# Graph network block: one row in eleven selected by TensorE with one-hot matmuls, the others gathered by GpSimd

## The edit

B is split into three bf16 parts whose sum is the float32 value: ScalarE rounds, VectorE subtracts, once, after B is stored. From the third iteration on, the last step of slots 1, 2 and 3 is not gathered. For these three steps (384 edges) the source indices ("names") are loaded as one row, broadcast over the partitions by a matmul, and copied to SBUF by ScalarE. For each of the 49 node tiles a one-hot of 128 x 384 in bf16 is made: 5 of every 7 by ScalarE (Abs of name minus node, then Relu of one minus that, over all five at once), 2 of every 7 by VectorE (is_equal). TensorE multiplies the three parts of the tile by it (147 matmuls of 384 columns per iteration, summed in PSUM), ScalarE copies the result, and three transposes bring the rows back to their partitions in PSUM, from where VectorE's maximum reads them. VectorE makes its one-hots for the next iteration between the counting one-hots and the maxima of each slot.

Besides, GpSimd's loop is written out and takes its indices from the index table directly, so ScalarE's index copies go; the stores of the running rows move from ScalarE's queue to SyncE's; several buffers share memory. The counting of a slot runs among the selection matmuls of the iteration two later.

```diff
+FIRST = 2
+ON_PE = 3
+BY_ACT, BY_DVE = 5, 2
+DVE_SPLIT = [(0, 4), (4, 8), (8, 11), (11, 14)]
...
             def gather(i, s, signals):
-                pool.wait_ge(idx_ready[s], i + 1)
-
-                if later(i):
+                if i:
                     pool.wait_ge(max_done[s], i)
                 pool.nop(nofuse=True)
-                for j in range(CHUNK):
+                k0 = i * (SLOTS * CHUNK) + s * CHUNK
+                for j in range(CHUNK if i < FIRST or s < SLOTS - ON_PE else CHUNK - 1):
                     pool.indirect_dma_start(
                         gat[:, s, j, :], None, B_rows,
-                        bass.IndirectOffsetOnAxis(ap=idx[:, s, j:j + 1], axis=0)).then_inc(signals[j], 16)
+                        bass.IndirectOffsetOnAxis(ap=src_t[:, k0 + j:k0 + j + 1], axis=0)).then_inc(signals[j], 16)
...
+            def split1(g):
+                ts = slice(g * GROUP, (g + 1) * GROUP)
+                act.activation(B_parts[0][:, ts, :], AB[:, ts, 0:D], ACT.Copy).then_inc(part1_ready, 1)
+            def split2(g):
+                ts = slice(g * GROUP, (g + 1) * GROUP)
+                act.wait_ge(rest_ready, g + 1)
+                act.activation(B_parts[1][:, ts, :], rest[g % 2], ACT.Copy).then_inc(part2_ready, 1)
...
+            def take_picked(i, q):
+                act.wait_ge(picked[q], turn_of(i, q))
+                act.activation(gT, pGT[q], ACT.Copy).then_inc(gT_ready, 1)
+            def one_hots(i, q, p):
+                n = (i - FIRST) * (NT // PERIOD) + p
+                r = (q * (NT // PERIOD) + p) % 2
+                if since(i, FIRST + 1) or p > 1:
+                    act.wait_ge(oh_act_used, n - 1)
+                for k in range(BY_ACT):
+                    t = p * PERIOD + k
+                    ins = act.activation(oh_act[r][:, k, :], names_sb, ACT.Abs, bias=node_neg[:, t:t + 1])
+                ins.then_inc(oh_far, 1)
+                act.wait_ge(oh_far, n + 1)
+                act.activation(oh_act[r], oh_act[r], ACT.Relu, bias=ones[:, 0:1], scale=-1.0
+                               ).then_inc(oh_act_ready, 1)
+            for i, q in pe_loops(act):
+                act.wait_ge(names_ready, i - FIRST + 1)
+                if since(i, FIRST + 1):
+                    act.wait_ge(oh_dve_ready, (i - FIRST) * (NT // PERIOD * BY_DVE))
+                act.activation(names_sb, names[q], ACT.Copy).then_inc(names_taken, 1)
+                act.wait_ge(names_taken, i - FIRST + 1)
+                for p in range(NT // PERIOD):
+                    one_hots(i, q, p)
+                    if p == 0 and since(i, FIRST + 1):
+                        take_picked(i - 1, 1 - q)
...
+            for i, q in pe_loops(pe):
+                if since(i, FIRST + 2):
+                    pe.wait_ge(gT_ready, i - FIRST - 1)
+                for t in range(NT):
+                    p, k = divmod(t, PERIOD)
+                    n = (i - FIRST) * (NT // PERIOD) + p
+                    if k == 0:
+                        pe.wait_ge(oh_act_ready, n + 1)
+                    elif k >= BY_ACT:
+                        pe.wait_ge(oh_dve_ready, n * BY_DVE + k - BY_ACT + 1)
...
+                    for part in range(3):
+                        mm = pe.matmul(pGT[q], B_parts[part][:, t, :], hot,
+                                       start=(t == 0 and part == 0), stop=(t == NT - 1 and part == 2))
...
+                    if t < SLOTS:
+                        histogram(i - FIRST, t)
+                    if t == 2 * PERIOD and since(i, FIRST + 1):
+                        turn_picked(i - 1, 1 - q)
+                    if t == 5 * PERIOD and not (isinstance(i, int) and i == LOOPS - 1):
+                        broadcast_names(i + 1, 1 - q)
...
+            def split_rest(g):
+                ts = slice(g * GROUP, (g + 1) * GROUP)
...
+                dve.tensor_tensor(rest[g % 2], AB[:, ts, 0:D], B_parts[0][:, ts, :], ALU.subtract
+                                  ).then_inc(rest_ready, 1)
+            def split3(g):
+                ts = slice(g * GROUP, (g + 1) * GROUP)
+                dve.wait_ge(part2_ready, g + 1)
+                dve.tensor_tensor(B_parts[2][:, ts, :], rest[g % 2], B_parts[1][:, ts, :], ALU.subtract
+                                  ).then_inc(parts_ready, 1)
...
+            def one_hots(i, q, lo, hi):
+                used = NT // PERIOD * BY_DVE - 1
+                for m in range(lo, hi):
+                    p, k = divmod(m, BY_DVE)
+                    t = p * PERIOD + BY_ACT + k
+                    if m < 2 * BY_DVE - 1:
+                        if since(i, FIRST + 1):
+                            dve.wait_ge(oh_dve_used, (i - FIRST) * used + m - 2 * BY_DVE + 2)
+                    else:
+                        dve.wait_ge(oh_dve_used, (i - FIRST) * used + max(m - 2 * BY_DVE + 1, 1))
+                    dve.tensor_scalar(oh_dve[(q * (used + 1) + m) % (2 * BY_DVE)], names_sb, node_col[:, t:t + 1],
+                                      None, ALU.is_equal).then_inc(oh_dve_ready, 1)
...
                     ALU.is_equal).then_inc(onehots[s], 1)
+                if since(i, FIRST - 1) and not (isinstance(i, int) and i == LOOPS - 1):
+                    if s == 0:
+                        dve.wait_ge(names_taken, i - FIRST + 2)
+                    one_hots(i + 1, 1 - q, *DVE_SPLIT[s])
...
+                    rows = gat[:, s, j, :]
+                    if on_pe and j == CHUNK - 1:
+                        rows = pG[q][:, (s - 1) * P:s * P]
+                        dve.wait_ge(pe_gathered[q], turn_of(i, q))
...
                         out=to[:, 0:D], in0=was[:, 0:D], scalar=drop[:, bass.ds(k0 + j, 1)],
-                        in1=gat[:, s, j, :], op0=ALU.add, op1=ALU.max)
+                        in1=rows, op0=ALU.add, op1=ALU.max)
```

More of the change, by code:

```diff
@@ L103, in gnn_block @@
         part_f = sb("part_f", [P, 1])
-        w0 = sb("w0", [P, 2 * D])
-        w0T = sb("w0T", [P, 2 * D])
+        w0_both = sb("w0_both", [P, 4 * D])
+        w0, w0T = w0_both[:, 0:2 * D], w0_both[:, 2 * D:4 * D]
         w1 = sb("w1", [P, 3, D])
@@ L121, in gnn_block @@
         src_t = sb("src_t", [P, STEPS], I32)
-        dst_t = sb("dst_t", [P, STEPS], I32)
-        tmp_i = sb("tmp_i", [P, STEPS], I32)
-        dst_f = sb("dst_f", [P, STEPS])
+        edges = sb("edges", [P, 14 * 3 * P // 2])
+        dst_f = edges[:, 0:STEPS]
+        dst_t = edges[:, STEPS:2 * STEPS].bitcast(I32)
+        tmp_i = edges[:, 2 * STEPS:3 * STEPS].bitcast(I32)
         keep = sb("keep", [P, STEPS])
@@ L153, in gnn_block @@
         nmr = sb("nmr", [P, NT])
-        H = sb("H", [P, GROUP, D])
-        hT = sb("hT", [P, GROUP, P])
+        tiles4 = sb("tiles4", [P, 4 * GROUP * D])
+        H, hT, z, smT = (
+            tiles4[:, GROUP * D * m:GROUP * D * (m + 1)].rearrange("p (j d) -> p j d", j=GROUP) for m in range(4))
         count = sb("count", [P, NT])
@@ L173, in gnn_block @@
             for m in range(3))
-        idx = sb("idx", [P, SLOTS, CHUNK], I32)
         oh_lo = sb("oh_lo", [P, SLOTS, CHUNK, P], BF16)
         oh_hi = sb("oh_hi", [P, SLOTS, CHUNK, NT], BF16)
-        z = sb("z", [P, GROUP, D])
-        smT = sb("smT", [P, GROUP, P])
+        PE_TILES = STEPS // CHUNK
+        B_parts = [tiles4[:, 0:NT * D // 2].bitcast(BF16).rearrange("p (t d) -> p t d", t=NT),
+                   AB[:, :, D // 2:D].bitcast(BF16), AB[:, :, 0:D // 2].bitcast(BF16)]
+        rest = [edges[:, GROUP * D * m:GROUP * D * (m + 1)].rearrange("p (j d) -> p j d", j=GROUP) for m in range(2)]
+        EPICK = ON_PE * P
+        one_hot = edges[:].bitcast(BF16).rearrange("p (r e) -> p r e", e=EPICK)
+        oh_act = [one_hot[:, BY_ACT * r:BY_ACT * (r + 1), :] for r in range(2)]
+        oh_dve = [one_hot[:, 2 * BY_ACT + r, :] for r in range(2 * BY_DVE)]
+        PERIOD = BY_ACT + BY_DVE
+        assert NT == PERIOD * (NT // PERIOD) and (NT // PERIOD) * BY_DVE == DVE_SPLIT[-1][1]
+        names_row = sb("names_row", [1, EPICK])
+        names_sb = w0_both[:, 0:EPICK]
+        spare = tiles4[:, NT * D // 2:4 * GROUP * D]
+        pe_src = spare[:, 0:PE_TILES]
+        pe_srcT = spare[0:PE_TILES, PE_TILES:PE_TILES + P]
+        node_col = spare[:, PE_TILES + P:PE_TILES + P + NT]
+        node_neg = spare[:, PE_TILES + P + NT:PE_TILES + P + 2 * NT]
+        node_i = sb("node_i", [P, NT], I32)
+        gT = b3_f[:, 0:EPICK]
         pT = psum("pT", [P, 2, 512])
@@ L184, in gnn_block @@
         iota_f = pO[:, 3 * P:4 * P]
+        pGT = [pM[:, q, 0:EPICK] for q in range(2)]
+        pG = [pM[:, 2 + q, 0:EPICK] for q in range(2)]
+        names = [pT[:, q, 0:EPICK] for q in range(2)]
         x_in = [sem(f"x_in{g}") for g in range(NG)]
@@ L229, in gnn_block @@
         hist_done = sem("hist_done")
+        node_ready = sem("node_ready")
+        pe_src_picked = sem("pe_src_picked")
+        pe_src_turned = sem("pe_src_turned")
+        pe_src_set = sem("pe_src_set")
+        pe_names_out = sem("pe_names_out")
```

(199 more changed lines are left out.)

44 lines of the change are left out of this document (17 added, 27 removed).

## The program it belongs to

```python
h = relu(layernorm(x))
# layer 0: W splits in two, so msg = A[dst] + B[src], with A and B one row per node
msg = concat([h[dst], h[src] - h[dst]]) @ W.T + b
x = x + relu(segment_max(msg, dst))
# layer 1: sums of the edge attributes, then three dense layers
h = relu(layernorm(x))
agg = segment_sum(edge_attr, dst)
t = relu(concat([h, agg, u[0]]) @ W1 + b1)
x = x + relu(t @ W2 + b2) @ W3 + b3
```

## The kernel as it stood

| what | value |
|---|---|
| median of three runs | 1210.59 us |
| the profiled execution, its own time | 1207.57 us |
| its span in the trace | 1205.8 us |
| TensorE busy | 150.9 us (13%) |
| VectorE busy | 709.3 us (59%) |
| ScalarE busy | 98.2 us (8%) |
| GpSimd busy | 883.9 us (73%) |
| chain that ended last | GpSimd 69%, issue 24% |
| granted TensorE clock, 0 to 60 us / 120 to 1120 us | 0.94 / 0.50 |
| TensorE busy, 0 to 60 us / 120 to 400 us | 33.8 us / 13.9 us |
| eight matmuls of the counting, at 606.4 us | 0.51 us |

### One profiled run, no edit

One profiled execution on the slowest core, in us unless ns is written; L12 is line 12 of the kernel. 1 busy time (PEld: TensorE's weight loads), 2 busy tenths in 40 slices (PEclk: granted clock), 3 DMA queues, 4 the chain that ended last, 5 costly groups with the idle time before them and its releaser, 6 DMA issues.

```text
span 1205.8 us, 11494 instructions
## 1 busy us (share of the span) xinstructions
PE 150.9 (13%) x1383; PEld 111.4 (9%) x1387; DVE 709.3 (59%) x2220; ACT 98.2 (8%) x308; POOL 883.9 (73%) x906
## 2 busy tenths in 40 slices
PE   6400000000000000000000000000000000000388
PEld 6300000000000000000000000000000000000255
DVE  7665565555645666456655565555555655556475
ACT  4400000000000000000000000000000000000275
POOL 4677777777777777777777777777777777776672
PEclk9855555555555555555555555555555555555599
DMA  7556565666666665666566656756565666664253
GB/s 203 153 161 208 192 211 206 209 208 207 209 208 207 209 208 196 218 211 208 180 210 234 209 164 213 244 175 208 192 241 173 208 208 208 208 207 178 79 150 102
DMA packets 82209, 235.92 MB, mean 196 GB/s; under 512 B 20433, under 2 KB 40273, under 8 KB 69010
## 3 DMA queue, kind: packets, MB, share of 16 engines
q10 hardware_dynamic: 15408, 109.19, 21.8%
q1 hardware_dynamic: 37714, 65.30, 20.6%
q0 software_dynamic: 29072, 61.27, 16.7%
HBM read 120.08 MB, written 115.60 MB: 195 GB/s over the span
## 4 chain that ended last, share of the span: by engine, by line
POOL 69%; issue 24%; PE 2%; DMA 2%; DVE 1%; SPq 1%; POOLq 1%; ACT 0%; ACTq 0%; DVEq 0%
POOL ring L406 66%; POOL ring L438 3%; SPq L326 1%; DVE stats L758 0%; PE pO L712 0%; POOLq L404 0%; PE pM L690 0%; PE pH L700 0%; PE pM L691 0%; DMA w<-L_gnn_W_dram 0%; DMA ring<-B_rows,idx 0%; DMA ring<-run_rows,end_i 0%; DMA B_rows<-AB 0%; DMA fix<-run_rows,fix_i 0%; DMA run_rows<-fix,fix_i 0%
## 5 line engine op out<-in xcount | busy, mean ns | idle before, releaser
L406 POOL DMA_INDIRECT ring<-B_rows,idx x832 | 819.8, 985 | 265.2 <-issue 253.3
L884 DVE SCALAR_TENSOR_TENSOR ring<-ring,drop 128x128 f32<-128x128 f32 x832 | 287.6, 346 | 432.2 <-DMA ring<-B_rows,idx 431.4
L896 DVE SCALAR_TENSOR_TENSOR ring<-ring,keep 128x128 f32<-128x128 f32 x832 | 286.4, 344 | 0.0
L644 PE MATMUL pH<-oh_hi,oh_lo 128*128 128x49 bf16 x832 | 53.5, 219 | 1005.3 <-DVE oh_hi L863 1005.3
L644 PEld LDWEIGHTS pH<-oh_hi,oh_lo 128*128 128x128 bf16 x832 | 39.7, 117 | 1019.2 <-DVE oh_hi L863 1019.2
L859 DVE TENSOR_TENSOR oh_lo<-pO,lo_b 128x1024 bf16<-128x1024 f32 x104 | 126.6, 1217 | 4.7 <-issue 4.7
L502 ACT ACTIVATE idx<-src_t 128x8 int32 (+1 forms) x100 | 20.9, 209 | 1004.2 <-DVE ring L896 1004.2
L438 POOL DMA_INDIRECT ring<-run_rows,end_i x49 | 48.1, 981 | 16.9 <-issue 14.6
L863 DVE TENSOR_TENSOR oh_hi<-pO,hi_b 128x392 bf16<-128x392 f32 x104 | 57.6, 554 | 0.0
L616 PE MATMUL pM<-w0T,AB 128*128 128x128 f32 x196 | 25.7, 285 | 5.2 <-ACT AB L462 4.8
L616 PEld LDWEIGHTS pM<-w0T,AB 128*128 128x128 f32 x196 | 23.8, 198 | 7.1 <-ACT AB L462 6.0
(11 more groups left out here) (119 smaller groups left out, 187.5 us busy)
## 6 DMA issues: line engine op xcount, KB each, us to landing
run_rows<-ring ACTq DMA_DIRECT2D x103, 1024.0 KB, 6.6
ring<-edge_attr_dram SPq DMA_DIRECT2D x104, 448.0 KB
ring<-B_rows,idx POOLq DMA_INDIRECT x832, 2.5
ring<-edge_attr_dram SPq DMA_DIRECT2D x104, 60.0 KB
X<-x_dram SPq DMA_DIRECT2D x6, 448.0 KB, 6.6
B_rows<-AB SPq DMA_DIRECT2D x7, 256.0 KB, 2.8
out_dram<-ring SPq DMA_DIRECT2D x7, 256.0 KB, 2.8
B_rows<-AB SPq DMA_DIRECT2D x7, 192.0 KB, 3.0
```

The costliest lines, as they stand in the source:

```text
L406: pool.indirect_dma_start(gat[:, s, j, :], None, B_rows, bass.IndirectOffsetOnAxis(ap=idx[:, s, j:j + 1], axis=0)).then_inc(signals[j], 16)
L644: mm = pe.matmul(pH[:, 0:NT], oh_lo[:, s, j, :], oh_hi[:, s, j, :], start=False, stop=False, skip_group_check=True)
L884: ins = dve.scalar_tensor_tensor(out=to[:, 0:D], in0=was[:, 0:D], scalar=drop[:, bass.ds(k0 + j, 1)], in1=gat[:, s, j, :], op0=ALU.add, op ...
L896: ins = dve.scalar_tensor_tensor(out=to[:, D:2 * D], in0=was[:, D:2 * D], scalar=keep[:, bass.ds(k0 + j, 1)], in1=att[:, s, j, :], op0=ALU ...
```

## Expected

The prediction took GpSimd's gather issue to bound the edge loop: 1210 - 93 (gathers dropped) + 30 (gathers stretched by VectorE's added work) + 8 (split at the start) = 1155 us, range 1112 to 1205; faster 0.83, same 0.04, slower 0.13.

## Measured

Run time went down by 4.6%.

The kernel with the change takes 1154.16 us (median of four runs, 1152.89 to 1156.34), against 1210.28 us (1208.87 to 1211.15) for the kernel before beside it. The ratio is 0.9543, with a 95% interval of 0.9531 to 0.9555. The profiled execution took 1153.59 us with a span of 1151.9 us. The forecast was 1155 us, 1112 to 1205.

The account below looks back on a forecast made before the run.

Parts of the forecast that it names:

- GpSimd bounds the loop before and after: Edge loop: 832 gathers issued without waiting, 1.29 us apiece, 1073 us in all; VectorE, TensorE and ScalarE have slack.
- The saving: GpSimd's gather path: 3 of 32 gathers dropped in 24 of 26 iterations, 72 x 1.29 = 93 us off.
- the other engines would hold up: Edge loop, per iteration: ScalarE gets 34 us, about 35 with copies, below GpSimd's 37.4; VectorE 4.6 on top of about 25.
- The feared slower side, TensorE at half clock: Selection matmuls: clock stays at 0.5, 48 us per iteration instead of 41.3, about 1370 us; slower in all 0.13.
- the 30 us that were to be given back: Edge loop: VectorE's 4.6 us more SBUF work meets three to four gathers per iteration, 0.35 us each, about 30 us.
- the price of 0.35 us: Edge loop: stretch of each gather that meets VectorE's added work; rows cited: 1.34 us beside short casts, 0.94 undisturbed.
- The 8 us for the split of B: Start of the kernel: the split's 14 subtractions hold gathers for perhaps 8 us.
- the sum of 38 us to give back: Whole kernel: 30 us from gathers stretched by VectorE's added work plus 8 us from the split, set against 93 us saved.

## Looking back

### Why the forecast came out right, and which of its terms were wrong

The main cause of the result: the time is GpSimd's, which issues one gather after the other, and 72 of 832 gathers are gone. With 75 gathers left out of the old kernel and nothing put in their place, the time fell from 1209.34 to 1117.99 us, 1.22 us per gather; so 72 are worth 88 us, or 90 without the 2.5 us by which the gathers left there grew longer. About 35 us come back because the 760 that are left take 1035 ns instead of 985, and 56 us remain (1210.28 to 1154.16). The change also writes out GpSimd's loop and moves the stores to another queue. These parts were not tried alone, but they leave little to explain: GpSimd's gathers are busy for 33.0 us less and idle before them for 22.7 us less, 55.7 us together, and the two profiled executions differ by 54.0 us.

Below, the stretch is what gathers take beyond 0.94 us each, the length of an undisturbed one. In place of the gathers left out, TensorE picks rows with one-hots: matrices that mark where the source index of an edge (its name) equals a node's number. Updates are the instructions by which VectorE makes the running maximum and the running sum. Most of VectorE's iterations run in a hardware loop; the others are written out, instruction by instruction.

- That GpSimd bounds the loop before and after was right: but for 2.1 us, and 11.2 us once ahead of the first, its gathers wait for nothing but their own issue.
- The saving was put at 93 us, 72 x 1.29. That holds by its own count, since it takes a gather with its stretch; counted by the run without such gathers it is 88 to 90.
- That the other engines would hold up was right. ScalarE's Abs and Relu took (441.3 + 318.4) / 24 = 31.7 us per iteration, forecast 34. VectorE's one-hots took 122.4 / 24 = 5.1 us, forecast 4.6.
- The feared slower side, TensorE at half clock, did not come: the granted clock was 0.92 to 0.94 of full speed from 120 to 800 us, where it had been 0.50 with the small counting matmuls alone, and 0.86 in the last stretch of the loop.
- The step that failed is the 30 us that were to be given back because VectorE's new one-hots meet three to four gathers per iteration and cost each 0.35 us. More gathers meet a one-hot than that: 124 start during one or up to 0.3 us ahead of it between 130 and 1040 us, about five per iteration. But each loses only 0.09 us on average. In the 20 iterations that stay in the hardware loop the stretch grew by 9.6 us, from 16.3 to 25.9. With the names for VectorE's one-hots read from PSUM instead of SBUF it was 16.0 us, and the kernel took 1140.82 us, 13.3 less.
- The row nearest to the price of 0.35 us was misread. The gather of 1.34 us in the old trace, 0.40 us longer than an undisturbed one, was put down to short casts. It starts 0.16 us behind an instruction with two inputs in SBUF, and the cast at 51.20 us had ended 0.66 us before it; a one-hot has one such input beside its column of node numbers.

```profile
52.13 0.69 DVE L838 TENSOR_TENSOR b_f<-b_f,b_part 128x512 f32<-128x512 f32 x1
52.29 1.34 POOL L406 DMA_INDIRECT ring<-B_rows,idx  x1 [0.30 <-issue]
```

- In place of the missing 20 us stood something that the forecast had not seen: the change writes out four more of VectorE's iterations (1, 2, 3 and 24 of 26). There a gather that starts at a bad moment is held through a run of updates and takes 2 to 4 us. The stretch of these four grew by 18.4 us, from 4.4 to 22.8. Writing out the same iterations in the old kernel, with nothing else of the change, made it 20.9 us slower (1230.27). Putting two of them back into the loop made the changed kernel 10.2 us faster (1143.94). The old trace showed it already: of its eight gathers of 2 us or more, seven lie under updates of its two written-out iterations, 0 and 25; the eighth is the one of 6.82 us under a long add, ahead of the loop.
- The 8 us for the split of B into three bf16 parts at the start were too many for the split: the gathers that meet its subtractions lose 3.5 us together, as in the lines below. Iteration 0 has 7.1 us more stretch all the same (18.6, 11.6 before), because three gathers held under its written-out updates lose 8.5 us instead of 4.1. VectorE comes to these updates later, at 77 us, and makes the first three slots of them without a pause; that this lengthens the holds was not tried alone.

```profile
63.99 1.09 DVE L1037 TENSOR_TENSOR AB<-edges,AB 128x896 bf16<-128x896 f32 x1
64.14 1.75 POOL L500 DMA_INDIRECT ring<-B_rows,src_t  x1 [0.30 <-issue]
65.18 1.09 DVE L1031 TENSOR_TENSOR edges<-AB,tiles 128x896 f32<-128x896 f32 x1
...
83.67 4.25 POOL L500 DMA_INDIRECT ring<-B_rows,src_t  x1 [0.30 <-issue]
```

So the sum of 38 us to give back met the 35 measured, but by luck: the one-hots cost a third of what was forecast, the split under half, and the form of VectorE's code, which the sum did not have, made up for them.

The Trainium skill ("SBUF — State Buffer", "Who interferes with whom") says that a VectorE instruction with two inputs in SBUF contends with a GpSimd instruction that reads SBUF, that a tensor_scalar can do so too where it runs in a mode that uses two ports, and that one with at most one SBUF input outside these modes does not. The trace agrees on which instructions slow a gather. In the hardware loop of the changed kernel, between 230 and 960 us, gathers that start under an update with both inputs in SBUF take 1.00 us on average, and under an update with its row in PSUM 0.94; under one-hots from SBUF they take 1.04 us, and with the names in PSUM 0.94. No run shows in which mode the one-hots ran.

### What to carry to other kernels

Where GpSimd's indirect DMAs set the pace, look at the length of single gathers, not only at their mean: of the 19 of 2 us and more in the changed kernel, 18 lie under runs of VectorE instructions with two SBUF inputs in written-out code, and one under a single long one. Write out (peel) as few iterations of such a loop as the waits need: four more cost the old kernel 20.9 us, and two fewer gave the changed one 10.2 us back. Give VectorE's filler work an operand in PSUM even if that makes it slower, as long as VectorE has time: here the one-hots grew by 45% and the kernel became 13 us faster. And a sum that comes out right does not show that its terms were right; each needs its own row or run.

### What was not expected of the hardware

The same update instructions, 0.26 us apart, hold a gather differently by how their code is written. In the hardware loop a gather that starts 0.15 us behind an update takes 1.01 us; in written-out code most of those that start at this point are held, while others slip through with 1.0 us. Of the gathers that start 0.14 to 0.165 us behind an update, 19 of 29 in the written-out iterations of the changed kernel took 1.5 us or more, and none of 143 in its hardware loop; in the old kernel with iterations 1, 2, 3 and 24 written out as well it was 23 of 31, and none of 119.

A held gather ends about 0.9 us, the length of an undisturbed one, behind the start of the first VectorE instruction that reads from PSUM: 178.15 us where the update with its row in PSUM began at 177.25, in the changed kernel, and 145.74 us where the one-hot of the counting began at 144.85, in the old kernel with the four iterations written out. All 18 gathers of 2 us or more in the written-out iterations of the changed kernel end 0.89 to 0.91 us behind such a start. An iteration of the kernel before loses about 0.8 us in the loop; written out, the same iterations lose 4 to 7 us. What in the loop's code lets the gather through (its register instructions are not in the profile) was not tried and stays open, as does what decides which gather of a written-out run is held.
